# Routed feed-forward: second-layer products with 128 moving columns instead of 64, and a later start of the pair-table copy

**Trace summary.** One profiled execution on the slowest core, in us unless ns is written; L12 is line 12 of the kernel. 1 busy time (PEld: TensorE's weight loads), 2 busy tenths in 40 slices (PEclk: granted clock), 3 DMA queues, 4 the chain that ended last, 5 costly groups with the idle time before them and its releaser, 6 DMA issues. The chain is left out here.

```text
span 1099.9 us, 20066 instructions
## 1 busy us (share of the span) xinstructions
PE 859.9 (78%) x5058; PEld 693.0 (63%) x5059; DVE 549.3 (50%) x2069; ACT 467.1 (42%) x1563; POOL 346.8 (32%) x537
## 2 busy tenths in 40 slices
PE   1505885979999998561999999948947269999996
PEld 0204664966666665461788888838937258888885
DVE  4307994856787785771233333337858213333332
ACT  1204552747888886520333333315743023333332
POOL 1002443004444443274132232333225512232322
PEclk9957886988999999555655555556955565555555
DMA  8330000000000000028323222210001822222220
GB/s 245 114 116 18 0 0 1 1 1 1 1 0 0 0 0 1 5 70 150 87 74 86 77 80 72 69 39 1 1 5 51 157 73 82 77 78 80 78 70 18
DMA packets 58277, 57.19 MB, mean 52 GB/s; under 512 B 8870, under 2 KB 55488, under 8 KB 57716
## 3 DMA queue, kind: packets, MB, share of 16 engines
q1 hardware_dynamic: 46996, 45.10, 14.6%
q0 software_dynamic: 6912, 8.53, 2.9%
q10 hardware_dynamic: 4320, 3.00, 1.6%
HBM read 42.29 MB, written 23.45 MB: 60 GB/s over the span
## 5 line engine op out<-in xcount | busy, mean ns | idle before, releaser
L1587 ACT ACTIVATE f_h<-psum,par 128x128 f32<-128x128 f32 x480 | 137.1, 369 | 243.5 <-PE psum L1555 243.4
L1564 PE MATMUL psum<-par,f_h 128*128 x960 | 233.5, 425 | 3.4 <-ACT f_h L1587 3.4
L1564 PEld LDWEIGHTS psum<-par,f_h 128*128 128x128 f32 x960 | 211.4, 325 | 29.5 <-issue 29.3
L1609 DVE TENSOR_TENSOR f_yu<-psum,f_b2r 128x64 f32<-128x64 f32 x240 | 42.7, 220 | 221.3 <-PE psum L1564 221.3
L1555 PE MATMUL psum<-f_xt,f_w1s 64*128 64x128 f32 x960 | 144.1, 450 | 0.0
L1555 PEld LDWEIGHTS psum<-f_xt,f_w1s 64*128 64x128 f32 x960 | 109.5, 313 | 26.0 <-issue 25.1
L1032 ACT ACTIVATE l_pr<-psum,l_nm 128x256 f32<-128x256 f32 x256 | 118.4, 482 | 14.5 <-DVE l_nm L1063 14.3
L1638 POOL DMA_INDIRECT out<-f_yo,f_pay x60 | 58.9, 982 | 159.5 <-DVE f_yo L1617 156.9
L1638 POOL DMA_INDIRECT t_mid<-f_yo,f_pay x60 | 59.0, 982 | 157.0 <-DVE f_yo L1617 153.7
L1060 DVE TENSOR_REDUCE l_sm<-psum 128x4 f32<-128x1024 f32 x64 | 78.4, 1225 | 22.5 <-PE psum L945 21.6
L1509 POOL DMA_INDIRECT disp<-f_dp,f_slot x64 | 64.1, 1002 | 52.3 <-DVE f_first L1370 33.7
(11 more groups left out here) (284 smaller groups left out, 1569.1 us busy)
## 6 DMA issues: line engine op xcount, KB each, us to landing
f_w1s<-pairs SPq DMA_DIRECT2D x120, 128.0 KB, 2.1
f_pay<-disp SPq DMA_DIRECT2D x120, 97.5 KB, 1.9
disp<-mc_fill ACTq DMA_DIRECT2D x30, 97.5 KB, 8.8
disp<-mc_fill SPq DMA_DIRECT2D x28, 97.5 KB, 7.1
xf<-x_feat SPq DMA_DIRECT2D x2, 1024.0 KB, 9.5
pairs<-weights SPq DMA_DIRECT2D x4, 448.0 KB
pairs<-weights SPq DMA_DIRECT2D x4, 384.0 KB
par<-small SPq DMA_DIRECT2D x1, 1312.0 KB
```

Of the source, the lines that this page charges most:

```text
L1564: last = nc.tensor.matmul(YY[1 - p][:, e * C:(e + 1) * C], hh[1 - p][:, e, b, :], w2p[:, ds(at[e * LAP + u] + b * C, C)], start=(b == 0), ...
L1587: last = nc.scalar.activation(hh[p][:, e, b, :], H[p][e][:, b * P:(b + 1) * P], ACT.Gelu, bias=b1[:, ds(at[e * LAP + u] + b, 1)])
L1609: nc.vector.tensor_tensor(yu[p][:, e, :], YY[p][:, e * C:(e + 1) * C], b2r[:, ds(at[e * LAP + v], C)], ALU.add)\
```

**Starting point.**

| | before |
|---|---|
| median of 2 executions | 1097.31 us (1096.95 to 1097.67) |
| the profiled execution's own time | 1101.62 us |
| its span in the profile | 1099.9 us, 20066 instructions |
| busy share of the span | PE 78%, PEld 63%, DVE 50%, ACT 42%, POOL 32% |
| second-layer products (L1564) | 960 records, 233.5 us busy, 425 ns each |
| first-layer products (L1555) | 960 records, 144.1 us busy, 450 ns each |
| Gelu (L1587) | 480 activations, 137.1 us busy |
| granted TensorE clock, 532 to 534 us | 1.00 |
| granted TensorE clock, 538 to 552 us, and 600 to 680 us | 0.50, PE busy 80.00 of the last 80 us |
| granted TensorE clock, 320 to 360 us (L2 attention) | 1.00 |

**Reference program.**

```python
def _L2_ffn_ref(x, Wg, bg, W1, b1, W2, b2):          # _L3_ffn_ref is the same
    TOP_K = 2
    B, L, D = x.shape
    E = W1.shape[0]
    xf = x.reshape(-1, D)
    gate_logits = xf @ Wg + bg
    top_w, top_i = jax.lax.top_k(gate_logits, TOP_K)
    top_w = jax.nn.softmax(top_w, axis=-1)
    w_dense = jnp.sum(jax.nn.one_hot(top_i, E, dtype=xf.dtype) * top_w[..., None], axis=1)
    out = jnp.zeros_like(xf)
    for e in range(E):
        h = jax.nn.gelu(xf @ W1[e] + b1[e], approximate=False)
        out = out + w_dense[:, e:e + 1] * (h @ W2[e] + b2[e])
    return out.reshape(B, L, D)

t = t + _L2_ffn_ref(_ln_t(t), ...)
t = t + _L3_attn_ref(_ln_t(t), ...)
t = t + _L3_ffn_ref(_ln_t(t), ...)
```

**Change tried.** The second-layer product reads 128 columns of the weight table instead of 64, from the same start; the output goes to 128 columns of PSUM per expert, of which the first 64 are read (the other 64 hold a product with whatever follows in the table). The experts' outputs lie 128 columns apart in the bank instead of 64. `par` is 64 columns longer, so that the last read stays inside it, and these columns are set to zero. In the first stage, SyncE waits for the landing of the weights (`w_in`) and of the tokens (`t_in`) before it issues the first copy of the pair table.

```diff
--- before.py
+++ after.py
@@ -146,7 +146,7 @@
         T = sb("T", [P, NT, C])
         w_raw = sb("w_raw", [P, RAW_COLS])
         w_hl = sb("w_hl", [P, HL_COLS], F32R)
-        par = sb("par", [P, SCOLS])
+        par = sb("par", [P, SCOLS + C])
         con = sb("con", [P, CCOLS])
         vm = sb("vm", [MEM, P])
         neg_half = sb("neg_half", [P, QT])
@@ -156,8 +156,8 @@
             lo, hi = SECTIONS[name]
             return w_hl[:, lo + a:(hi if b is None else lo + b)]
 
-        def prm(name):
-            return par[:, SMALL[name][0]:SMALL[name][1]]
+        def prm(name, more=0):
+            return par[:, SMALL[name][0]:SMALL[name][1] + more]
 
         def cst(name):
             return con[:, CONSTS[name][0]:CONSTS[name][1]]
@@ -259,7 +259,7 @@
             for half in range(2):
                 sp.dma_start(xf[half * C:(half + 1) * C, :, :], x_feat).then_inc(x_in, 16)
             sp.dma_start(con[:, :], consts).then_inc(w0_in, 16)
-            sp.dma_start(par[:, :], small).then_inc(w0_in, 16)
+            sp.dma_start(par[:, 0:SCOLS], small).then_inc(w0_in, 16)
             for half in range(2):
                 sp.dma_start(w_raw[half * C:(half + 1) * C, 0:L0_COLS], weights[:, 0:L0_COLS]).then_inc(w0_in, 16)
             sp.dma_start(vm[:, :], vmem).then_inc(w0_in, 16)
@@ -267,6 +267,8 @@
             for half in range(2):
                 sp.dma_start(w_raw[half * C:(half + 1) * C, L0_COLS:RAW_COLS],
                              weights[:, L0_COLS:RAW_COLS]).then_inc(w_in, 16)
+            sp.wait_ge(w_in, 32)
+            sp.wait_ge(t_in, 16)
             for i in range(2):
 
                 table = pairs[i].rearrange("(k e c) h -> k e c h", e=2, c=C)
@@ -355,6 +357,7 @@
         def _(dve):
             nc.vector.memset(neg_half[:, :], -0.5).then_inc(consts_set, 1)
             nc.vector.memset(zero1[:, :], 0.0).then_inc(consts_set, 1)
+            nc.vector.memset(par[:, SCOLS:SCOLS + C], 0.0)
             nc.vector.memset(nri[:, :], 0.0).then_inc(consts_set, 1)
             dve.wait_ge(x_in, 32)
             with dve.Fori(0, B - 3, 4) as b:
@@ -1205,7 +1208,7 @@
     yu = [sb(f"{tag}_yu{p}", [P, 2, C]) for p in range(2)]
     yw = [sb(f"{tag}_yw{p}", [P, C]) for p in range(2)]
 
-    b1, b2, w2p = prm(f"{tag}_b1"), prm(f"{tag}_b2"), prm(f"{tag}_2")
+    b1, b2, w2p = prm(f"{tag}_b1"), prm(f"{tag}_b2"), prm(f"{tag}_2", C)
     bg = prm(f"{tag}_bg")
     rev = mc["rev"].unsqueeze(1).to_broadcast([P, QT, E])
     wg_at = SECTIONS[f"{tag}_g"][0]
@@ -1561,8 +1564,9 @@
                     need(pe, s_["cu"], 2 * (i - 2))
                     for e in range(2):
                         for b in range(HB):
-                            last = nc.tensor.matmul(YY[1 - p][:, e * C:(e + 1) * C], hh[1 - p][:, e, b, :],
-                                                    w2p[:, ds(at[e * LAP + u] + b * C, C)], start=(b == 0), stop=(b == HB - 1))
+                            last = nc.tensor.matmul(YY[1 - p][:, 2 * C * e:2 * C * (e + 1)], hh[1 - p][:, e, b, :],
+                                                    w2p[:, ds(at[e * LAP + u] + b * C, 2 * C)],
+                                                    start=(b == 0), stop=(b == HB - 1))
                     last.then_inc(s_["yy"], 1)
 
             def begin(lap):
@@ -1606,7 +1610,7 @@
                 v = (u + 1) % LAP
                 dve.wait_ge(s_["yy"], i + 1)
                 for e in range(2):
-                    nc.vector.tensor_tensor(yu[p][:, e, :], YY[p][:, e * C:(e + 1) * C], b2r[:, ds(at[e * LAP + v], C)], ALU.add)\
+                    nc.vector.tensor_tensor(yu[p][:, e, :], YY[p][:, 2 * C * e:2 * C * e + C], b2r[:, ds(at[e * LAP + v], C)], ALU.add)\
                         .then_inc(s_["cu"], 1)
                 dve.wait_ge(s_["cu"], 2 * i + 1)
                 nc.vector.scalar_tensor_tensor(out=yw[p][:, :], in0=yu[p][:, 0, :], scalar=pay[u][:, G_LO:G_LO + 1],
```

**Estimate beforehand.** The prediction took TensorE, at half clock, to set the pace in the routed loops. From 1097 us it took 133 us for the full clock and added 4 us for the late pair table: 968 us, range 940 to 1,175 us.

**Effect.** The kernel now needs 5.9% less time.

| | before | after |
|---|---|---|
| median of 2 executions | 1097.31 us | 1032.45 us (1031.38 to 1033.52) |
| ratio to the kernel before | | 0.9409, 95% interval 0.9365 to 0.9453 |
| span of the profiled execution | 1099.9 us | 1029.6 us |
| second-layer products, 960 records | 233.5 us, 425 ns each | 146.9 us, 299 ns each |
| first-layer products, 960 records (unchanged by the diff) | 144.1 us, 450 ns each | 90.5 us, 309 ns each |

A forecast was written before the change was run, and what follows sets the result against it.

The forecast's parts named there:

- The main cause: Routed loops: 128 moving columns likelier than not keep or bring back TensorE's 2.4 GHz; faster by over 2% given 0.63.
- a tile at the full clock: Routed loops: 1.79 + 0.35 = 2.14 us a tile, ScalarE and scatter fitting in; 118 x 1.13 = 133 us back.
- The sum: Whole kernel: 1097 - 133 + 4 = 968 us.
- The late start of the pair table: First stage: copies started behind the first loads move its end later by an estimated 4 us, on the path.
- The rival: Both routed loops: clock stays 0.50, wider records cost 0.6 us in each of 120 tiles, about 1,172 us; slower 0.32.
- The price at full clock: Second-layer products at 2.4 GHz: 64 more columns cost about 0.04 us a record, 0.35 us a tile.
- The price at half clock: Second-layer products at 1.2 GHz: 64 more columns cost about 0.07 to 0.09 us a record, 0.6 to 0.7 us a tile.

**Why the prediction was right about the direction and the range, and twice too large in the gain.**

The prediction was 968 us, a gain of 129 us, with a range of 940 to 1,175 us; the kernel went from 1097.31 to 1032.45 us, a gain of 65 us.

**The main cause, forecast rightly: the unread columns bring TensorE's clock from 1.2 to 2.4 GHz in the routed loops.** Before, the granted clock from 540 to 690 us was 0.50, with TensorE busy for 150.00 of 150.00 us; after, it was 0.95. With the 64 columns alone put back, and everything else of the change kept, the clock was 0.50 again and the kernel took 1101.74 us, so nothing else of the change gains anything. The clock shows in work that the diff doesn't touch: the first-layer records went from 450 to 309 ns.

The Trainium skill (TensorE: Matmul & The Clock Gate, "What's actually happening") puts it as "the default state is throttled, and activity releases the throttle". The traces agree with the two levels, and with the release in the changed loop: the clock is 0.50 from 538 to 540 us, with TensorE busy throughout, and 1.00 again from 541 us. They don't show the default at the start: for the first 15 us TensorE has no products and the granted clock reads 1.00, while from 50 to 60 us, idle again, it reads 0.50. The same section's table calls the state of 2.4 GHz busy; here the records kept TensorE busy for all of 150 us, with 64 and with 96 columns, at 1.2 GHz, and the measurement decides. What this kernel can say is only this: with 64 and with 96 columns in the second-layer products a TensorE busy without a break stayed at 0.50, and with 128 it didn't. Why, no run here shows.

That the clock would come back was a guess, with 0.63 on it, and in part luck: nothing in the trace of before could settle it, and the same thinking applied to 96 columns, which expected a clock between the two, failed. Its ground was also thinner than the prediction had it, that stages with 256 and more moving columns run at 0.9 to 1.0. The L2 attention is at 1.00 from 320 to 360 us, but the stretch from 110 to 300 us is at 0.86, and the L3 attention from 739 to 759 us at 0.50, with records of 256 and 512 columns in it.

In the kernel before, the clock is 1.00 as the loop begins, behind products with 512 moving columns, and still 1.00 from 532 to 534 us, after TensorE had waited 1.55 us for the first Gelu. From 534 to 536 us it is 0.55, with TensorE busy without a break, then 0.50, and it doesn't come back. After the change it falls in the first tiles as well, to 0.50 from 538 to 540 us, and comes back. The timeline of later tiles of the changed kernel shows the same once more:

```profile
643.42 0.47 PE L1546 MATMUL psum<-con,f_pay 128*128 128x128 f32 x1 [2.15 <-DMA f_w1s<-pairs]
...
643.82 1.23 PE L1558 MATMUL psum<-f_xt,f_w1s 64*128 64x128 f32 x8
...
644.98 2.07 PE L1567 MATMUL psum<-par,f_h 128*128 x8
...
647.20 1.23 PE L1558 MATMUL psum<-f_xt,f_w1s 64*128 64x128 f32 x8
...
650.11 0.27 PE L1546 MATMUL psum<-con,f_pay 128*128 128x128 f32 x1
650.31 0.71 PE L1558 MATMUL psum<-f_xt,f_w1s 64*128 64x128 f32 x8
```

After an idle wait of 2.15 us for a load, eight first-layer records take 1.23 us, the length they have at half clock; two tiles later they take 0.71 us again. The wide loop also loses the clock, but wins it back, and the narrow one never did in the traces here. The Trainium skill (TensorE: Matmul & The Clock Gate, "HAM oscillation — how this bites in real kernels") describes a kernel whose waits for transfers put the array back to half clock again and again. The trace agrees, in small: the granted clock is 0.83 from 575 to 585 us and from 610 to 620 us, 0.66 from 640 to 650 us, and 1.00 between, and ahead of these falls stand idle waits for a load of 2.13, 1.83 and 2.15 us. Not every such wait brings one: after 2.10 us at 562.04 us the clock stays at 1.00. With ten buffers and no such wait it was 1.00 from 540 to 640 us.

**The step that failed, in size: a tile at the full clock.** The prediction priced it at 2.14 us, as TensorE's 1.79 us and 0.35 us for the columns, and held that ScalarE (1.14 us) and the scatter (0.98 us, GpSimd's part alone, without the landing) fit in. Two errors are in it. The columns cost 0.06 us a tile, not 0.35 us (0.99 against 0.93 us for the eight records), so TensorE itself needs only 1.84 us. And the average tile took 2.63 us, since the prediction left out the way of a buffer. A tile's rows and weights lie in one of six buffers, and a new load waits until the scatter of the tile six before has landed. At 3.27 us a tile, six tiles give that way 19.6 us, and it never showed. At 1.84 us they would give it 11.0 us. It needs more: 2.84 us from a scatter's issue until SyncE may load again (549.54 to 552.38 us), 2.73 us from there until the tile's transpose can start (555.11 us), and 11.00 us from there to the tile's own scatter (566.11 us), 16.57 us in all. The last part is long since the second layer of a tile stands behind the transposes of later ones, which wait for their loads too. The average over the loop is six times 2.63 us, 15.8 us. TensorE's wait for transfers, none before, became 53.7 us ahead of the transposes.

That this is the cause, and not SyncE's issues or the transfers, was shown: with ten buffers instead of six the changed kernel took 958.02 us, a tile 1.98 us, the transfers ran at 125 GB/s instead of 91, and behind the first three transposes of a loop TensorE waited for no transfer any more. In the kernel before, ten buffers changed nothing (1101.65 us, ratio 1.0021, interval 0.9988 to 1.0053). So of the gain that the full clock offered, 74 us (1032.45 to 958.02 us) stayed hidden behind six buffers; part of them is the clock, which no longer fell. The predicted 968 us lies near the kernel with ten buffers, but not for its reasons: its tile of 2.14 us has 0.29 us too much for the columns, and nothing for the 0.14 us by which the tiles there were longer than 1.84 us.

**The sum.** From the first to the sixtieth transpose the two loops became 32.0 us (187.3 to 155.3 us) and 32.4 us (187.7 to 155.3 us) shorter, 64 us together. The late table took back some 4 us. The span of the profiled executions fell by 70.3 us and the medians by 65 us; what the loops and the table leave lies in the stretch between the loops, 7.3 us shorter (178.4 to 171.1 us from the last transpose of one loop to the first of the next), and behind the second, 3.1 us shorter (18.9 to 15.8 us). The first of these is in part chance: with 64 columns put back, at half clock, the same stretch took 173.5 us. Also, the execution profiled of the kernel before, at 1101.62 us, was 4 us above its median.

**The late start of the pair table: 4 us lost, as forecast, with no working behind the size.** The prediction had it move the end of the first stage by an estimated 4 us, and gave no row for that number. SyncE's last copy starts 3.9 us later (84.79 to 88.68 us), and with this part and no extra columns the kernel is slower by a ratio of 1.0034 (1.0005 to 1.0064), 3.7 us with 0.5 to 7 us possible. The first copy is issued 19 us later (6.61 to 25.53 us) but the last only 3.9 us, as two of the early copies had taken 12.0 and 5.4 us to issue. The loads ahead of them gained nothing: those of the tokens took 15.8 us to land both times, the weights 18.6 and 18.7 us.

**The rival, overpriced.** Had the clock stayed at half, the prediction gave 1,172 us, for 0.6 us a tile. At half clock the wide records cost about 0.1 us a tile: in the two tiles above, which ran at half, a tile takes 3.38 us (643.82 to 647.20 us) against 3.27 us. 120 tiles of that and the table make an estimated 1114 us. With 96 columns instead of 128, where the clock did stay at half, the kernel took 1111.62 us. The upper end of the range was wider than it had to be. The price at full clock came from a group of four records in another stage, which take 0.16 us each; I took the difference to these second-layer records for the columns' cost. It wasn't, and why that other group is slower wasn't examined. The price at half clock had no row of its own: the same group takes 1.11 us for four at half clock (95.89 to 97.00 us), which would have made 0.44 us a tile. In the kernel before, eight transposes with 128 moving columns take 1.62 us at half clock (753.95 to 755.57 us), 0.20 us each, no more than the 0.22 us of a narrow second-layer record; that row would have put the cost near nothing.

**What to carry to other kernels.**

Where TensorE is busy without a break and still granted half its clock, it is worth trying more moving columns per product, even unread ones; but try the full step, since half of it only cost time here. Before pricing the faster loop, add up the way of each buffer, from load through use and store to the next load, and divide by the number of buffers: what was hidden behind the slow engine can become the next bound, and here four more buffers were then worth 74 us, after 65 us from the change itself. A part of a change that only shifts issues on a queue others wait for at a barrier should be timed alone.

**What the runs showed of the hardware that I had not expected.**

- The clock's answer to the columns was all or nothing in this loop: 64 columns 0.50, 96 columns 0.50, 128 columns 0.95.
- Doubling the moving columns of a float32 product with 128x128 stationary values from 64 to 128 cost 0.06 us for eight records at 2.4 GHz (0.93 to 0.99 us) and about 0.1 us at 1.2 GHz.
- Most of the 28 copies from HBM to HBM held SyncE's queue for about 2.6 us each, whether they moved 384 KB or 64 KB (of the two 64 KB copies at the end, 2.61 and 0.59 us); 77.5 us of SyncE's time went into them before and 62.5 us after, and the other engines waited at the barrier for the last (VectorE 40.15 us before, 43.57 us after).
